# A chunk's VectorE work given ticks of its own, and the second expert weights copied by ScalarE into three buffers

## The edit

- `second_weights` is gone from VectorE. ScalarE's `first_weights` becomes `weights`: one table load, then the copy of w1 and that of w2. The w2 buffers are three instead of two (the third is a tile of its own), and the copy waits for the output product three blocks earlier.
- VectorE's chunk work: `mixed` at tick 15 (SUMMED), `stated` at 16, `scaled_means` at 18, the three taps of one half at 21 and the three of the other at 22.
- GpSimd's `deviations` takes one power of 4 columns at tick 17; the other variance's power is one operation of 32 columns behind the loop.
- `SQUARED_FIRST = (6, 9, 26)`: four more squarings in attention. The 14 left are done two per period at ticks 13, 14, 17, 18, ... 37, 38, and the responses at tick 40 (ScalarE's copies at 41) instead of behind the loop. `TICKS` is 51.
- The first turns go half by half: those of half 0 wait only for half 0's convolutions.
- VectorE no longer announces that it has read a block's rows (`rows_read`); SyncE's fetch waits for `outs` instead.

```diff
-SQUARED_FIRST = (5, 8, 22)
+SQUARED_FIRST = (6, 9, 26)
...
+        w2 = w2 + [S.sb("third_w2", GROUP)[:, :]]
...
-        FETCHED_BACK, STATED, ROOTED, SCALED, TURNED, INPUT, CONVOLVED = 17, 15, 16, 18, 19, 19, 21
-        TICKS = CONVOLVED + 2 + PERIOD * (CHUNKS - 1) + 1
+        FETCHED_BACK, SUMMED, STATED, ROOTED, SCALED, TURNED, INPUT, CONVOLVED = 17, 15, 16, 17, 18, 19, 19, 21
+        TICKS = CONVOLVED + HALVES + PERIOD * (CHUNKS - 1)
...
-        LATE = TICKS - 1 - (NSQUARES - SQUARED_FIRST[-1])
+        SQUARED, RESPONDED = 13, 40
         def squares_due(t):
-            m = SQUARED_FIRST[-1] + t - LATE
-            return m if SQUARED_FIRST[-1] <= m < NSQUARES else None
+            k, part = divmod(t - SQUARED, PERIOD)
+            m = SQUARED_FIRST[-1] + 2 * k + part
+            return m if part < 2 and SQUARED_FIRST[-1] <= m < NSQUARES else None
...
-                sp.wait_ge(s["rows_read"], n + 1)
+                if n >= RING:
+                    sp.wait_ge(s["outs"], n - RING + 3)
...
-                pool.tensor_tensor(of.pair(of.inverse, tiles), of.pair(of.spreads, tiles), of.pair(of.mhalves, tiles), ALU.pow
-                                   ).then_inc(front.rstd_ready, 1)
+                pool.tensor_tensor(of.both[:, tiles], of.wide_var[:, tiles], of.mhalf[:, tiles], ALU.pow
+                                   ).then_inc(s["scaling"], 1)
...
+            pool.wait_ge(front.moments, at(CHUNKS, 7, 0))
+            pool.tensor_tensor(of.rstd[:, :], of.vpe[:, :], of.mhalf[:, :], ALU.pow).then_inc(front.rstd_ready, 1)
...
+                if t == RESPONDED:
+                    responses()
...
-            pe.wait_ge(s["conv"], 6 * CHUNKS)
...
-            for mh in range(2):
-                for h in range(HALVES):
+            for h in range(HALVES):
+                pe.wait_ge(s["conv"], 6 * CHUNKS - 3 * (HALVES - 1 - h))
+                for mh in range(2):
...
                 act.activation(w1[n % 2], W1[:, bass.ds(e, HID0)], ACT.Copy).then_inc(s["w1_in"], 1)
+                act.wait_ge(s["outp"], n)
+                act.activation(w2[n % 3], W2[:, bass.ds(e, HID0)], ACT.Copy).then_inc(s["w2_in"], 1)
...
-            def convolved(i, n):
-                tap = 2 - n
-                for h in range(HALVES):
+            def convolved(i, h):
+                for n, tap in enumerate(range(PAD - 1, -1, -1)):
...
-            def second_weights(n):
-                e = dve.value_load(table.weights_at[n:n + 1, 0:1], min_val=0, max_val=(EXPERTS - 1) * HID0)
-                dve.wait_ge(s["outp"], n + 1)
-                dve.tensor_copy(w2[n % 2], W2[:, bass.ds(e, HID0)]).then_inc(s["w2_in"], 1)
...
-                dve.wait_ge(s["outs"], n + 3)
-                dve.sem_inc(s["rows_read"], 1)
...
-                if t + 2 < BLOCKS:
-                    second_weights(t + 2)
+                if due(t, SUMMED) is not None:
+                    mixed(due(t, SUMMED))
                 if due(t, STATED) is not None:
-                    mixed(due(t, STATED))
                     stated(due(t, STATED))
-                for n in range(TAPS - 1):
-                    if due(t, CONVOLVED + n) is not None:
-                        convolved(due(t, CONVOLVED + n), n)
+                for h in range(HALVES):
+                    if due(t, CONVOLVED + h) is not None:
+                        convolved(due(t, CONVOLVED + h), h)
...
+            dve.wait_ge(front.rstd_ready, 1)
```

More of the change, by code:

```diff
@@ L87, in __init__ @@
         self.stats = S.sb("stats", 6 * TILES)
-        self.mean, self.var, self.apart = (S.sb(n, TILES) for n in "mean var apart".split())
-        self.spreads, self.inverse, self.mhalves = (S.sb(n, 2 * TILES) for n in "spreads inverse mhalves".split())
-        self.vpe, self.wide_var = (self.spreads[:, k * TILES:(k + 1) * TILES] for k in range(2))
-        self.rstd, self.both = (self.inverse[:, k * TILES:(k + 1) * TILES] for k in range(2))
-        self.mhalf = self.mhalves[:, 0:TILES]
-    def pair(self, t, tiles):
-        return t[:, :].rearrange("p (k n) -> p k n", k=2)[:, :, tiles]
+        self.mean, self.var, self.vpe, self.rstd, self.mhalf, self.apart, self.wide_var, self.both = (
+            S.sb(n, TILES) for n in "mean var vpe rstd mhalf apart wide_var both".split())
     def of_chunk(self, dve, xs, i):
@@ L1703, in mixed_space_phase @@
         g3 = gsb[:, :].rearrange("p (g n) -> p g n", g=GROUPS)
-        s = {n: S.sem(n) for n in ("added deviating g_mm g_out "
+        s = {n: S.sem(n) for n in ("added deviating scaling g_mm g_out "
                                    "windows zeroed scalars hn hn_turned hT u_mm u v0 conv kept "
@@ L1888, in input_product, with responses @@
                           stop=True).then_inc(s["u_mm"], 1)
+            def responses():
+                pe.wait_ge(s["zeroed"], 1)
+                pe.wait_ge(squares.copied, NSQUARES)
+                for q in range(2):
+                    for g in range(q * 16, (q + 1) * 16):
+                        mm = pe.matmul(pb[6 + q][0:GC, (g % 16) * REACH:(g % 16 + 1) * REACH], b_own[:, g * GC:(g + 1) * GC],
+                                       c3[:, g, 0:REACH], start=True, stop=True)
+                    mm.then_inc(s["g_mm"], 1)
             rows_turned(0)
@@ L1940, in _ @@
             for mh in range(2):
-                all_copied(8 * (mh + 1))
+                all_copied(12 + 4 * mh)
                 for gq in range(GROUPS // 4):
@@ L2119, in last_tap, with responses_kept @@
                                ).then_inc(s["v0"], 1)
-            first_weights(0)
-            first_weights(1)
+            def responses_kept():
+                act.wait_ge(s["zeroed"], 3)
+                for q in range(2):
+                    act.wait_ge(s["g_mm"], q + 1)
+                    act.activation(g3[:, q * 16:(q + 1) * 16, POS - 1:],
+                                   pb[6 + q][0:GC, :].rearrange("p (g n) -> p g n", g=16), ACT.Copy).then_inc(s["g_out"], 1)
+            weights(0)
+            weights(1)
             for t in range(TICKS):
@@ L2132, in _ @@
                     squares.kept(act, squares_due(t - 1), squares_b, squares_c)
+                if t == RESPONDED + 1:
+                    responses_kept()
                 if t + 2 < BLOCKS:
-                    first_weights(t + 2)
+                    weights(t + 2)
                 for h in range(HALVES):
```

33 lines of the change are left out of this document (9 added, 24 removed).

## The program it belongs to

```python
# second layer: each token goes to its 2 best of 8 experts (hidden width 256)
h = gelu(tokens @ w1[e].T); y = h @ w2[e].T
out = out + gate[:, e:e + 1] * y
# third layer
h = rmsnorm(layernorm(x)) ; u = h @ Win + b_in
u = depthwise causal convolution of u over time, 4 taps, + conv_b
hc = einsum('bdr,drs->bds', hc, A) + u_t * Bv ; y = einsum('bds,ds->bd', hc, Cv)   # a scan over time
x = x + y @ Wout + b_out
```

## The kernel as it stood

| what | value |
|---|---|
| median of 3 runs | 968.83 us |
| the profiled execution's own time | 969.83 us |
| its span | 968.0 us |
| TensorE busy | 851.7 us (88%) |
| VectorE busy | 533.3 us (55%) |
| ScalarE busy | 450.2 us (47%) |
| GpSimd busy | 454.5 us (47%) |
| mean granted TensorE clock | 0.958 |

### Profiler output for the unedited kernel

One profiled execution on the slowest core, in us unless ns is written; L12 is line 12 of the kernel. 1 busy time (PEld: TensorE's weight loads), 2 busy tenths in 40 slices (PEclk: granted clock), 3 DMA queues, 4 the chain that ended last, 5 costly groups with the idle time before them and its releaser, 6 DMA issues. The chain is left out here.

```text
span 968.0 us, 24963 instructions
## 1 busy us (share of the span) xinstructions
PE 851.7 (88%) x9254; PEld 720.2 (74%) x9254; DVE 533.3 (55%) x1543; ACT 450.2 (47%) x991; POOL 454.5 (47%) x475
## 2 busy tenths in 40 slices
PE   4999999999999877977788799999958999999990
PEld 1777777777777676865666599999855689999990
DVE  4666666566665653557678484563666622222226
ACT  5545454453544235446446675333415534444443
POOL 3233443533535544677565100237031676677764
PEclk9999999999999878999789999999969999999995
DMA  7676900000000001343321020000050123232336
GB/s 245 231 273 259 392 20 6 22 8 14 14 9 21 26 22 55 92 137 102 96 71 45 4 23 3 3 4 1 1 222 1 41 76 90 78 93 85 87 110 173
DMA packets 72147, 78.77 MB, mean 81 GB/s; under 512 B 14285, under 2 KB 55892, under 8 KB 71536
## 3 DMA queue, kind: packets, MB, share of 16 engines
q1 hardware_dynamic: 61024, 59.02, 19.4%
q0 software_dynamic: 9152, 16.84, 5.2%
q10 hardware_dynamic: 1872, 1.58, 0.5%
HBM read 31.79 MB, written 47.64 MB: 82 GB/s over the span
## 5 line engine op out<-in xcount | busy, mean ns | idle before, releaser
L465 POOL TENSOR_TENSOR attn_qd<-attn_qT,attn_qpow 128x512 f32<-128x512 f32 x32 | 51.3, 1602 | 130.3 <-DVE attn_qT L799 130.3
L1359 ACT ACTIVATE routed_hT<-routed_hid,routed_B 128x256 f32<-128x256 f32 x160 | 65.7, 470 | 81.0 <-PE routed_hid L1282 81.0
L1799 POOL DMA_INDIRECT mixed<-ssm_H,ssm_target x78 | 80.9, 1037 | 45.0 <-DVE ssm_H L2244 23.6
L1200 POOL DMA_INDIRECT results<-routed_outs,routed_target x80 | 78.4, 981 | 30.2 <-issue 16.2
L1185 POOL DMA_INDIRECT queue_in<-routed_XN,routed_slot x64 | 63.7, 995 | 45.6 <-DVE routed_slot L1460 22.2
L1294 PE MATMUL routed_outp<-routed_W,routed_hT 128*128 128x128 f32 x640 | 77.8, 275 | 0.0
L1282 PE MATMUL routed_hid<-routed_cols,routed_W 128*128 128x256 f32 x320 | 75.8, 380 | 0.5 <-DVE routed_cols L1508 0.5
L1294 PEld LDWEIGHTS routed_outp<-routed_W,routed_hT 128*128 128x128 f32 x640 | 74.7, 192 | 0.1
L455 POOL DMA_INDIRECT sorted_rows<-attn_sent_rows,attn_slot x56 | 57.2, 1022 | 18.3 <-issue 14.2
L1282 PEld LDWEIGHTS routed_hid<-routed_cols,routed_W 128*128 128x128 f32 x320 | 57.7, 190 | 6.9 <-ACT routed_shared L1338 0.7
L329 ACT ACTIVATE attn_kd<-attn_turn,attn_kpow 128x256 f32<-128x256 f32 x56 | 23.5, 470 | 77.3 <-PE attn_turn L614 77.3
(11 more groups left out here) (344 smaller groups left out, 2239.0 us busy)
## 6 DMA issues: line engine op xcount, KB each, us to landing
sorted_rows<-attn_vacant SPq DMA_DIRECT2D x8, 2080.0 KB, 8.7
queue_in<-attn_empty SPq DMA_DIRECT2D x8, 645.0 KB, 7.1
routed_rows<-queue_in SPq DMA_DIRECT2D x40, 129.0 KB, 2.3
ssm_H<-sorted_rows SPq DMA_DIRECT2D x39, 130.0 KB, 2.1
results<-attn_zero SPq DMA_DIRECT2D x8, 512.0 KB, 8.4
ssm_turn_buf<-mixed SPq DMA_DIRECT2D x16, 256.0 KB
routed_W<-m1w SPq DMA_DIRECT2D x2, 2048.0 KB, 9.8
xs<-x SPq DMA_DIRECT2D x8, 256.0 KB, 4.4
```

The costliest lines, as they stand in the source:

```text
L465: pool.tensor_tensor(wide(of_pair(qd, p)), wide(of_pair(qT, p)), qpow[:, p * P:(p + 1) * P].unsqueeze(1).to_broadcast([P, BATCH, P]), ALU. ...
L1200: pool.indirect_dma_start(results, bass.IndirectOffsetOnAxis(target[:, n:n + 1], 0), outs[t % KEPT_BACK][:, j * P:(j + 1) * P], None, boun ...
L1359: last = act.activation(hT[t % 2][:, m * GROUP:(m + 1) * GROUP], banks[q % 4][:, (m % 2) * GROUP:(m % 2 + 1) * GROUP], ACT.Silu, bias=B1[: ...
L1799: pool.indirect_dma_start(results, bass.IndirectOffsetOnAxis(target[:, 2 * q + j:2 * q + j + 1], 0), outs[q][:, j * P:(j + 1) * P], None, ...
```

## A guess before measuring

VectorE was late and TensorE paid, with a chain interleaved with squarings behind the last block. Terms 0.6 - 14.4 - 2.3 - 0.7 - 6.4 = -23.2 us gave 946.6 profiled, 946 median; range 937 to 959 us.

## Measured

Run time went down by 2.3%.

The changed kernel took 946.95 us (median of 4 runs, 946.55 to 947.08). In the same runs the kernel before took 969.08 us (967.61 to 970.68). The ratio is 0.9771, 95% interval 0.9754 to 0.9788. The profiled execution took 946.93 us with a span of 945.1.

What follows compares the result with a forecast made beforehand.

Steps and rivals of the forecast that it cites:

- Blocks 23 to 38: Second phase's loop, block 23's to block 38's scaling: 3.35 us a tick instead of 4.31 over 15 blocks, -14.4 us.
- The heaviest piece between two copies of turned rows: VectorE's loop work: the longest piece between copies of turned rows falls from 4.8 us to 2.3.
- Blocks 16 to 23: Loop stretch paced by GpSimd's scatters: two powers shrink by 0.93 us each, -2.3 us, bounds -1 and -3.
- Attention's end: End of first phase: four more squarings there delay the second phase's start, +0.6 us, bounds 0 and +1.5.
- Block 38 to the sum: From block 38's scaling to chunk 7's sum: 10.5 us instead of 11.2, -0.7 us, bounds -2 and +1.
- Sum to the turns' end: Chunk 7's sum to VectorE's eighth copy of first turns: 27.8 us instead of 34.2, partly half clock, -6.4 us.
- The rest: The 32-column power behind the loop (some 7.5 us, covered), the windows' transfers and the third phase: nothing.
- What would show it: Signs: 23 to 38 in some 50 us, turned-row waits below 8, clock near 1.0 in loop, ScalarE over 85% busy.
- A: Rival: hand-overs eat the slack, 3.75 us a tick and a tail of 31 us, 955 us; chance 0.22.
- B: Rival: floors are reached, 3.2 us a tick and the tail at full clock, 940 us; chance 0.09.
- C: Rival: pauses keep TensorE at 1.2 GHz in the loop, a tick of 6.2 us, 991 us; chance 0.06.
- D: Rival: 0.87 us belongs to any step behind a scaling, ScalarE's copies fall on the path, 968 us; chance 0.03.

Runs made afterwards that it cites:

- b1: Kernel before, without VectorE's wait on its own result after scaling a block (SyncE's fetch waits for outs); load and w2 copy stay: 954.77 us, ratio 0.9881.
- e5: e1 with VectorE's wait on its own result and the announcement rows_read put back: 965.26 us, ratio 0.9967.
- e1: Changed kernel with the table load and w2 copy given back to VectorE, still without the wait on its own result: 951.36 us, ratio 0.9833.
- b2: Kernel before with only the chunk work spread over ticks of its own, the power a tick later: 975.57 us, ratio 1.0063.
- b3: b1 with the chunk work also spread over ticks of its own: 961.27 us, ratio 0.9910.
- e2: Changed kernel with sum, statistics and taps grouped again, first turns waiting for both halves: 961.88 us, ratio 0.9922.
- e4: Changed kernel with idle TensorE filler products of 512 columns added in the tail: 947.35 us, ratio 0.9811.
- e6: Changed kernel with responses' copies at tick 47, chunk 7's scaled_means ahead of chunk 6's taps, chunk 7's tokens two steps earlier: 942.88 us, ratio 0.9744.
- e7: e6 with TensorE filler products of 256 columns fitted to the tail's gaps: 939.67 us, ratio 0.9682.
- e9: Changed kernel with the first turns of both halves waiting for both halves' convolutions of chunk 7: 950.97 us, ratio 0.9805.
- e3: Changed kernel with squarings back to (5, 8, 22), one per tick in the last ticks, and responses behind the loop: 956.27 us, ratio 0.9890.
- e8: Changed kernel with VectorE's wait on its own result and rows_read put back, no load or w2 copy behind it: 949.91 us, ratio 0.9787.

## Looking back

### Why the prediction was right, and where not

It gave 946.0, and 946.95 was measured; sum -23.2 against -22.8. Step by step:

- **Blocks 23 to 38** (-14.4, measured -16.1). The pace was 3.25 us a tick against 3.35, close to the floor of 3.2, and the engine that sets it is the one named for the floor, TensorE (97% busy). The step behind it was loosely read. "What is gone is 4 x (0.87 + 0.31)" put the wait on its own result, the load and the copy into one lump. All of it did go, so the sum held; but the runs price the lump's parts very unequally: the wait 13 to 14 us of the total (b1, e5), the move of copy and load 4 (e1). Who had read only "w2 goes to ScalarE" would have credited the wrong line. The bound "half of the 0.87 still between its steps" did not occur. "Four engines come within 5% of one another" was wrong for two of them. From block 23 to 38 four ticks held 12.6 us of TensorE's work (12.8 forecast) and 10.1 of GpSimd's, with its gaps some 12.5 (12.2), but only 11.2 of VectorE's (12.6) and 10.5 of ScalarE's (12.2). The working added the durations of single instructions, and these overlap: ScalarE's add up to 46.8 us in the stretch, of which 39.2 is busy time. So the two engines between the products had slack, and TensorE's floor of 3.2 was nearly reached.
- **The heaviest piece between two copies of turned rows** (4.8 to 2.3 us) was counted as a gain without a condition. b2 and b3 show that it is none where ScalarE then waits longer for the scale, and e2 shows that it is worth some 13 us in the changed kernel. The prediction had priced the parts together and could not have told this.
- **Blocks 16 to 23** (-2.3, measured -1.6) is inside its bounds, but the +1.5 before block 16, which was not foreseen, takes it back: from the phase's start to block 23 it was 74.2 us before and 74.0 after. The five kernels with the changed kernel's code up to there (the changed one, e4, e6, e7, e9) took 72.9 to 75.2, and shared it differently between the two stretches (22.6 to 24.4 for blocks 16 to 23, 24.2 before). So this gain is not borne out. Before block 16 TensorE stood 4.88 us at 425.26 for rows and ran at half clock for 13.0 us (6.8 before); no cause is claimed.
- **Attention's end** (+0.6, measured -1.5) is not to be told from the spread of 5 us of that mark over the kernels. The nine with the four squarings more start the phase at 378.5 us in the mean, the five without at 378.3.
- **Block 38 to the sum** (-0.7, measured +0.7), wrong in sign and within its bound of +1. The term had chunk 6's and chunk 5's work, but not the responses' copies, which ScalarE makes at 508.18 and 509.06 ahead of chunk 5's last tap and which VectorE's taps wait for (1.13 us at 510.39). e6, where they are moved, takes 10.86.
- **Sum to the turns' end** (-6.4, measured -5.4). The mechanism was right: half clock from 512.06 to 535.95; e3 shows that the squarings' leaving pays in spite of it. The mis-sized term is "sum to scale 6.0": it took 7.07 (512.64 to 519.71), because chunk 6's taps not only took their 2.3 us but waited 1.42 for ScalarE first. Then ScalarE did not normalize at once but 0.55 later, behind tap 0 of chunk 6. e6, where both are moved, takes 25.35. From the end of normalizing to `channels` it was 4.06 us for 4.05 forecast, and half 1's taps ended 20.1 us after the sum for 18.3. That the whole is only 1.0 off is in part luck: behind these taps it took 8.7 us and not 9.5, of which 0.5 had been added by rounding 27.3 up to 27.8.
- **The rest** (0, measured -0.4). The power of 32 columns took 5.44 us and not 7.5, and nobody waited for it.
- **What would show it**: all of it was seen but one: ScalarE was busy 39.20 of 48.70 us, 80% and not over 85%, since its instructions overlap at their ends (first item).

The rivals: A (3.75 us a tick) would have needed a hand-over to cost in each tick; VectorE and ScalarE had slack and it did not. e2's 3.93 is slower than A's pace, but by one heavy tick in four. B was nearly reached in the loop and not in the tail. e7's 939.67 is close to B's 940 by coincidence: its tail is at full clock, but it also has e6's shorter chain, and e4, with the full clock alone, stayed at 947.35. C did not occur, as no pause of TensorE from block 23 to 38 was above 1.2 us; its tick of 6.2 should have been 6.4, twice the 12.8 by four, which makes its 991 some 3 us more. D is refuted by e1 and b1.

### What to carry to other kernels

Look for an engine that waits on its own result with a register load behind it: here that pair cost 0.96 us a block where the load alone cost 0.15 and the wait alone 0.23, and taking the wait out (the other engine waits for a count that exists anyhow) gave some 13 us. Price parts of a change in the surrounding in which they run: spreading work over ticks cost 5 to 6.5 us in one surrounding and gave some 13 in another; where it cost, another engine waited longer for what now came a tick later. Don't add up durations of one engine's instructions where they overlap: read its busy time. In a tail of dependent links, order each engine's list by the last chain first and only then fill TensorE's gaps, with pieces shorter than the gap.

### What the runs showed of the hardware that was not expected

- VectorE: from the start of a scaling (a pair of 128x128) to the start of the next instruction 0.52 us; with a table load between 0.67 (e1); with a wait on its own result 0.75 (e8); with the load behind that wait 1.48 (e5).
- TensorE's granted clock fell to 0.5 at 512.06 us in the changed kernel, behind a pause of 2.92 us, and stayed there with gaps of 0.8 to 3.2 us between its products; it stayed at 1.00 behind the sum when fillers of about 0.5 us a product stood in the gaps (e7).
- GpSimd's power took 1.02 us for 4 columns and 5.44 for 32, so eight times the columns in 5.3 times the time.
